# Writing out the batch loops of attention cores, projections and the retention stage in a decoder of two layers

### What is the reference?

```python
x = x + _L0_attn_ref(ln(x), ...)        # silu(q), silu(k), silu(v); causal softmax(q k^T) v; Wo
x = x + _L0_xattn_ref(ln(x), ctx, ...)  # softmax(mask(q k^T / 4)) v; Wo; keys and values from ctx
x = x + _L0_ffn_ref(ln(x), ...)         # top-1 of 8 experts: gelu(x w1[e] + b1[e]) w2[e] + b2[e], gated
x = x + _L1_attn_ref(ln(x), ...)        # retention: ret_t = 0.5 sigmoid(x W)_t + 0.5 ret_(t-1); ln; gelu net; ln
x = x + _L1_xattn_ref(ln(x), ctx, ...)  # softmax(q k^T / 4) v; W_O
x = x + _L1_ffn_ref(ln(x), ...)         # ternary weight, 8-bit activations, one product
```

### What was edited?

Every batch loop becomes a loop of the program that emits the code, so that every batch has instructions of its own, with constant semaphore values and constant addresses. `batches` and `pipelined` serve the projections and the retention stage; the other five places are the five engines of a core. The loop over the experts' slots stays as it was.

```diff
 def batches(eng):
     for par in ALLX:
         yield 0, par, par
-    with eng.Fori(1, B // 2) as it:
+    for it in range(1, B // 2):
         for par in ALLX:
             yield it, par, it * 2 + par
...
 def pipelined(eng):
     for par in ALLX:
         yield 0, par, par, par == 0, 2
-    with eng.Fori(1, B // 2 - 1) as it:
+    for it in range(1, B // 2 - 1):
         for par in ALLX:
             yield it, par, it * 2 + par, False, 2
...
                 batch(0, 1, 1)
-                with dve.Fori(1, B // 2 - 1) as it:
+                for it in range(1, B // 2 - 1):
                     for par in ALLX:
                         batch(it, par, it * 2 + par)
                 batch(B // 2 - 1, 0, B - 2)
...
```

More of the change, by code:

```diff
@@ L847, in _ @@
                 sp_batch(0, 1, 1)
-                with sp.Fori(1, B // 2 - 1) as it:
+                for it in range(1, B // 2 - 1):
                     for par in ALLX:
@@ L941, in _ @@
                 batch(0, 1, 1)
-                with pool.Fori(1, B // 2 - 1) as it:
+                for it in range(1, B // 2 - 1):
                     for par in ALLX:
@@ L1086, in _ @@
                 batch(0, 1, 1)
-                with pe.Fori(1, B // 2 - 1) as it:
+                for it in range(1, B // 2 - 1):
                     for par in ALLX:
@@ L1150, in _ @@
                 batch(0, 1, 1)
-                with act.Fori(1, B // 2 - 1) as it:
+                for it in range(1, B // 2 - 1):
                     for par in ALLX:
```

### What did one profiled run look like?

How to read it: one execution, slowest core, us unless ns; L and a number is a source line. 1 busy time by engine, 2 the same in 40 slices (tenths; PEclk the granted TensorE clock), 3 DMA queues, 4 the chain that set the end, 5 groups by cost and what they waited for, 6 DMA issues and landing times. The chain is left out here.

```text
span 2727.3 us, 44615 instructions
## 1 busy us (share of the span) xinstructions
PE 2288.6 (84%) x12404; PEld 1204.1 (44%) x12453; DVE 1523.8 (56%) x4210; ACT 1245.9 (46%) x1912; POOL 737.8 (27%) x898
## 2 busy tenths in 40 slices
PE   7968989968679999999719999389996969999965
PEld 3423434445423333334609999256664512222233
DVE  6756667715467776774500000346644568878857
ACT  4635555515526665665103333123323737767720
POOL 4541212213443232221140000354442522212220
PEclk9968999989879999999859999699998969999987
DMA  3456565434764554433645454210003775646331
GB/s 127 154 157 138 127 158 124 118 102 154 250 143 95 132 123 112 116 99 111 216 160 190 173 186 161 75 36 0 0 0 101 249 168 111 149 101 138 106 103 50
DMA packets 222554, 341.87 MB, mean 125 GB/s; under 512 B 44460, under 2 KB 144300, under 8 KB 214188
## 3 DMA queue, kind: packets, MB, share of 16 engines
q1 hardware_dynamic: 187604, 267.89, 36.3%
q10 hardware_dynamic: 31704, 63.58, 7.4%
q0 software_dynamic: 3072, 8.39, 1.0%
HBM read 226.03 MB, written 111.81 MB: 124 GB/s over the span
## 5 line engine op out<-in xcount | busy, mean ns | idle before, releaser
L1102 ACT ACTIVATE core_probs<-core_t 128x1024 f32<-128x1024 f32 (+3 forms) x768 | 684.9, 915 | 434.5 <-PE core_t L1024 188.5
L982 PE MATMUL core_s<-core_ks,core_qs 96*128 96x512 bf16 (+3 forms) x1536 | 513.7, 374 | 114.5 <-DMA core_ks<-qk_split 61.5
L1021 PE MATMUL core_t<-core_qs,core_ks 99*128 99x512 bf16 (+3 forms) x1536 | 484.8, 361 | 32.6 <-DMA core_qs<-core_maxrow 28.5
L1166 DVE CUSTOM_DVE_ANT_0 core_scratch<-core_s,core_add_q 128x512 f32<-128x512 f32 x512 | 341.8, 690 | 159.8 <-PE core_s L982 134.2
L982 PEld LDWEIGHTS core_s<-core_ks,core_qs 96*128 96x128 bf16 x1536 | 147.0, 99 | 545.2 <-DVE core_rowmax L1166 241.6
L1008 PE MATMUL core_o<-core_probs,core_vs 128*32 128x512 f32 (+3 forms) x3072 | 371.2, 555 | 1.0 <-ACT core_probs L1102 0.9
L1169 DVE TENSOR_REDUCE core_rowmax<-core_s 128x1 f32<-128x512 f32 x512 | 325.5, 683 | 70.3 <-PE core_s L982 62.7
L1166 DVE CUSTOM_DVE_ANT_0 core_scratch<-core_s,core_ahead_q 128x128 f32<-128x128 f32 (+3 forms) x512 | 236.8, 487 | 116.2 <-PE core_s L982 100.8
L893 POOL CAST core_maxpart<-core_rowmax 128x16 bf16<-128x16 f32 x96 | 18.8, 196 | 871.2 <-issue 384.8
L1021 PEld LDWEIGHTS core_t<-core_qs,core_ks 99*128 99x128 bf16 x1536 | 147.8, 99 | 159.9 <-issue 36.9
L1744 DVE TENSOR_TENSOR moe_y<-moe_bank,moe_b 128x256 f32<-128x256 f32 x39 | 16.6, 425 | 323.2 <-PE moe_bank L1685 323.2
(11 more groups left out here) (223 smaller groups left out, 3184.2 us busy)
## 6 DMA issues: line engine op xcount, KB each, us to landing
moe_w1t<-in_moe_w ACTq DMA_DIRECT2D x39, 1024.0 KB, 4.9
qk_split<-proj_parts SPq DMA_DIRECT2D x96, 384.0 KB, 2.7
v_heads<-proj_v SPq DMA_DIRECT2D x24, 1024.0 KB, 5.1
core_vs<-v_heads SPq DMA_DIRECT2D x24, 1024.0 KB, 10.7
core_over<-attn_recips SPq DMA_DIRECT2D x96, 256.0 KB
attn_turned<-core_turned SPq DMA_DIRECT2D x96, 256.0 KB, 8.3
core_qs<-qk_split SPq DMA_DIRECT2D x42, 384.0 KB, 5.3
core_ks<-qk_split SPq DMA_DIRECT2D x42, 384.0 KB, 8.0
```

The costliest lines, as they stand in the source:

```text
L982: nc.tensor.matmul(s_bank[slot_of(u) % RING_BANKS][:, 0:n], qs[par][0:SROWS, h, i * P:(i + 1) * P], ks[par][0:SROWS, h, 0:n], start=True, ...
L1021: last = nc.tensor.matmul(out, ks[par][0:MROWS, h, kt * P:(kt + 1) * P], qs[par][0:MROWS, h, c0:N], start=True, stop=not masked)
L1102: nc.scalar.activation(probs[s % 2][:, 2 * pair:2 * pair + 2, c0:N], t_bank[pair][:, :, c0:N], ACT.Exp, scale=scale).then_inc(s_exp[pair], 1)
L1166: nc.vector.tensor_tensor_reduce(out=scratch[slot_of(u) % RING_BANKS][:, 0:n], in0=bank[:, 0:n], in1=add, scale=1.0, scalar=-3.0e38, op0=A ...
```

### How long did it take before?

| | |
|---|---|
| time, median of 3 runs | 2735.41 us (2729.0 to 2736.53) |
| profiled execution, its own time | 2729.0 us |
| its span | 2727.3 us |
| granted TensorE clock, mean | 0.91 |
| PE busy | 2288.6 us (84%) |
| DVE busy | 1523.8 us (56%) |
| ACT busy | 1245.9 us (46%) |
| POOL busy | 737.8 us (27%) |
| instructions recorded | 44615 |
| instruction queues q8 and q14 | 71 packets, 1.16 MB and 103 packets, 0.84 MB |

### What was predicted before the run?

The prediction took TensorE, nearly always busy in the cores and fed by VectorE's row maxima, as the bound. Removing jump stalls of 21.2 us and 1 to 3 us of slow clock gave 2712 us, range 2702 to 2724 us.

### Did it help?

Faster: a run takes 1.0% less time than it did.

The changed kernel takes 2705.43 us, median of 4 runs (2702.41 to 2708.89), against 2734.01 us for the kernel before, median of 4 runs (2729.0 to 2736.53). The ratio is 0.9898, 95% interval 0.9878 to 0.9919: 27.9 us less, between 22 and 33 us.

A forecast was written before the change was run, and what follows sets the result against it.

The forecast's parts named there:

- The gain of 22 to 24 us that was added up: Three cores: 21.2 us from stalls at the jumps back, plus 1 to 3 us from the slow clock behind them.
- core 0's share: Core 0, jump back in the middle of its eight batches: TensorE's wait for VectorE, 7.57 us, would go.
- the slow clock behind the stalls: TensorE after each core's stall: some slow clock should go as well, an estimated 1 to 3 us in all.
- the jump, and refetching, makes VectorE's idle time: VectorE in the cores: 8.00 us idle without releaser, read as the jump back fetching just-run code again.
- the three stalls reach the end, 21.2 us: Cores: VectorE stalls longer than the slack of three score banks reach the end; 7.57 + 6.02 + 7.57 = 21.2 us.
- the three terms: Losses at the jump back in cores 0, 2 and 1: 7.57, 6.02 and 7.57 us.
- Core 1's term: Core 1: quads across the jump 22.86 us apart against 15.29 us for the next pair, 7.57 us lost.
- projections, retention and register work give nothing: Outside the cores: batches already evenly spaced; register arithmetic for waits lies off the path; no gain.
- straight code brings no new cost: Two more batches of code per core and in most programs: straight code seems fetched ahead, no new cost expected.
- The rival on record: Each engine pays stalls like the 8 us one at several places, about 2750 us; slower by over 0.3%: chance 0.03.

### Why was the prediction right?

**The main cause.** VectorE's loop in each attention core jumps back once, to code that has to be fetched again; VectorE stands still for 6.6 to 8.4 us, TensorE runs out of free score banks behind it and waits 4.7 to 7.6 us, and its granted clock then falls to 0.50. Writing out that one loop of VectorE, and nothing else, brought the kernel to 2702.8 us (ratio 0.9902), against 2705.4 us (0.9898) for the whole change. Writing out everything except that loop left it where it was, 2730.2 us beside 2728.8 us (ratio 1.0006, 0.9989 to 1.0022). With VectorE looping over single batches in two of the cores, so that the register work stays and three short jumps take the place of a long one, it took 2708.1 us (0.9916, 0.9887 to 0.9945).

**The forecast.** 2712 us with a range of 2702 to 2724 us was forecast, and 2705.43 us was measured. The gain of 22 to 24 us that was added up is near the 23.3 us that the profiles show for the three cores, but in part by luck: core 0's share was too large and the slow clock behind the stalls too small, as worked out below.

**That the jump, and refetching, makes VectorE's idle time: right.** The idle time had no releaser in the profile, so it could have been register arithmetic as well. The sequencer's rows place it: in core 2 the compare-and-branch takes 63 ns and the loop's first instruction starts 7.2 us later. The loops over single batches rule register arithmetic out, since they keep it and show no such stall. That the code is fetched again is borne out by three things. With VectorE looping over single batches, bodies of 204 and 268 recorded instructions jumped in 0.3 to 0.4 us, three times each, where bodies of 406 to 536 took 6.6 us and more. The second instruction queue moved 103 packets in the kernel before, 91 with VectorE's loops written out and 84 with the short bodies, so longer code cost fewer fetches, and short bodies fewer still. And with the loop rotated by seven of a batch's sixteen steps, so that the jump came while the DMA engines were idle and as much code was fetched (104 packets), the stall fell to about 3 us (2719.8 us, ratio 0.9962, 0.9944 to 0.9979). The Trainium skill, "Runtime: NRT & Kernel Launch", section "Instruction fetch mechanics", says that code is prefetched in line only and that a taken branch out of the window held forces a fetch of the target; the runs agree. It gives room for 512 instructions on most engines and 2048 on TensorE. TensorE's body in core 0, 893 recorded instructions and 668 products beside them, did jump in 0.3 us, as that says; VectorE's of 406 did not, which lies under the figure of 512. So a body under that figure is not safe here. Where between 268 and 406 the limit lies was not tried, and why it lies under 512 is open.

**That the three stalls reach the end, 21.2 us: right, but the three terms measure different things.** Those of cores 0 and 2 were TensorE's waits, 7.57 and 6.02 us; that of core 1 was what GpSimd's quads (the row maxima of four heads) lost across the jump, 7.57 us, which holds the wait of 4.72 us and the slow clock behind it. Per core, from the first score product to the output stage, the profiles with the long jump at the start of a batch (the kernel before, and the one with everything else written out) and the four without a long jump (in this order: the changed kernel; VectorE's core loops alone written out; each of them as two loops of one round; loops over single batches) give, in us:

| | with the long jump | without | mean difference | forecast |
|---|---|---|---|---|
| core 0 | 370.3, 374.1 | 367.8, 370.9, 361.1, 364.5 | 6.1 | 7.57 |
| core 1 | 528.0, 527.0 | 519.8, 518.5, 519.7, 519.7 | 8.1 | 7.57 |
| core 2 | 413.1, 415.3 | 402.7, 406.6, 406.2, 404.7 | 9.1 | 6.02 |

The sum is 23.3 us, inside what the timed runs allow (22 to 33 us). Core 1's term holds within the spread of single profiles. Core 2's, TensorE's wait of 6.02 us, is not what the stall costs: GpSimd's quads across the jump were 21.60 us apart and 11.8 us for the same quad in other batches, 9.8 us.

**That the slow clock costs 1 to 3 us in all: too small.** It costs about that much in each core. By the granted clock TensorE worked at half speed for 3.8, 5.9 and 8.0 us behind the stalls of cores 0, 1 and 2, so an estimate of what was lost is 1.9, 3.0 and 4.0 us. In the kernel before, core 2 behind its stall, in stretches of 3 us with the granted clock third from the end:

```profile
2411.00:2414.00 3.00, 3.00 (x20) 0.85 (x16) 2.70 (x5) 2.18 (x3) 0.00 (x0) 1.00 0.16 63
...
2423.00:2426.00 3.00, 2.42 (x9) 0.89 (x10) 2.32 (x4) 0.81 (x2) 0.00 (x0) 0.50 0.99 259
2426.00:2429.00 3.00, 3.00 (x13) 0.62 (x11) 1.98 (x3) 1.83 (x2) 0.00 (x0) 0.50 0.88 310
2429.00:2432.00 3.00, 3.00 (x11) 0.93 (x8) 0.98 (x2) 0.75 (x1) 0.00 (x0) 0.57 0.19 72
2432.00:2435.00 3.00, 3.00 (x19) 0.85 (x16) 2.64 (x5) 2.02 (x3) 0.00 (x0) 1.00 0.01 3
```

PE is shown busy all through, with 11 to 13 products in 3 us instead of 20. That is 1.2 instead of 2.4 GHz for some 8 us, about 4 us of work lost, which fits the difference between 6.02 and 9.8 us. The Trainium skill, "TensorE: Matmul & The Clock Gate", section "HAM oscillation — how this bites in real kernels", describes this loss behind gaps between bursts of products; the trace agrees.

**That core 0 gives 7.57 us: unclear, and in these profiles less.** Its wait and the slow clock come to 9.5 us. In the one profile of the changed kernel core 0 is only 2.5 us shorter, and over six profiles 6.1 us, but the four without the long jump differ by 9.8 us among themselves. Each batch of core 0 starts with a wait for the DMA that brings the row maxima (in the changed kernel 1.9 to 2.8 us, six times, often with a slow clock behind it). In the kernel before, the batch with the stall did not have that wait: by the profile the stall hid it. How much of core 0's share is lost in this way can't be told from single profiles.

**That projections, retention and register work give nothing: right.** Outside the cores the two spans differ by 0.4 us, and the change without VectorE's core loops has a ratio of 1.0006 (0.9989 to 1.0022), so at most 3 us. VectorE's own register work in the cores was kept with the loops over single batches, which still gave 0.9916.

**That straight code brings no new cost: right.** Written out, VectorE, ScalarE and TensorE show no new idle time without a releaser in a core: the longest is 1.5 us of ScalarE, which was there before. The rival on record, straight code that outruns its fetching, did not come.

### What carries over to other kernels?

Look at each engine's own jumps in the trace, the time from the compare-and-branch to the loop's first instruction. Here VectorE's loop was free with a body of 268 recorded instructions and expensive with one of 406, TensorE's was free with 893, and one engine's loop was the only one worth writing out. If a long loop must stay, put its jump where the DMA engines are idle, or cut its body in two. And price a stall by the spacing of a steady marker across it, not by the wait of the engine it holds up, since the slow clock behind a wait can cost more than the wait.

### What was not expected of the hardware?

- The fetch of code behind a jump shares the DMA engines with the kernel's loads: 2.8 to 3.0 us with them at most 5% busy, 6.6 to 10.2 us over the three cores with them full.
- A single wait of TensorE of 1.74 us in a stretch of dense products was followed by about 6 us at half clock, and one of 0.78 us was not. Length alone does not decide it: at the start of the second batch of core 0, a wait of 1.66 us (the kernel before) was followed by a half clock and waits of 1.96 us (loops over single batches) and 2.04 us (everything else written out) by 8 us at full clock.
- TensorE's body of 765 recorded instructions, its 544 products not counted, jumps back in 0.3 us and VectorE's of 406 in 7.2 us, both in core 2.
- Where a stall in core 0 fell together with a wait for a DMA at the start of a batch, removing the stall brought that wait back.
